# Two gated layers with experts: order of the merge's rounds, and choosing experts in two groups

## The chip, the cores and the metric

The kernel runs on one NeuronCore of one Trainium2 chip. The time is the device time of one execution in microseconds. The kernel before took 775.36 us (median of 3 runs, 775.06 to 776.37).

## The reference, cut to what matters

Input `x` is 16 batches of 128 rows of 256 values, all float32. Four sublayers follow each other, each behind a layer norm, each added to `x` with a tanh gate:

```python
x = x + tanh(g_xattn[0]) * L0_xattn(layernorm(x), k, bias, ctx, ctx)   # long convolution, gated, 8 heads
x = x + tanh(g_ffn[0])   * L0_ffn(layernorm(x), ...)                   # 32 experts, best 4 by logits + bias
x = x + tanh(g_xattn[1]) * L1_xattn(layernorm(x), ctx, mask)           # softmax(x ctx^T / 16, masked) ctx
x = x + tanh(g_ffn[1])   * L1_ffn(layernorm(x), ...)                   # 32 experts, up to 8 by threshold

# routing of the first:   logits = x @ gate_w.T + gate_b; top 4; softmax over the four
# routing of the second:  probs = softmax(x @ gate_weight.T); top 8; renormalise; cumulative sum;
#                         keep while cum < 0.8 (at least one); renormalise again
```

There are 2048 tokens, held as 16 tiles (`NT`) of 128 rows.

## The kernel before, in words

Each engine has one instruction stream that it takes in order; semaphores join them. The stages follow each other:

1. The convolution (to about 140 us), one step per head and tile.
2. `prepare(0)`, the first routing (about 131 to 184 us). TensorE turns the 16 normed tiles in eight groups of two (`all_transposes`), ScalarE and VectorE copy the groups in turns (`xa`, `xv`), and TensorE computes each group's logits two groups later; behind the last it runs seven wide matmuls of ones (`keep_warm(7)`, L889). VectorE copies its groups, computes the small parameters (validity of the mask, row homes, a bias), adds the router's bias, finds each tile's largest eight (`max`, L1375), takes them out (`match_replace`, L1397), compares to get the mask of chosen experts (`mask_e`, L1400), and from it the counts per expert (`n_e`, L1411, from a matmul, L973), unit tables and row searches. GpSimd's `ranks` counts each token's rank from the same mask.
3. `experts(0)` (to about 410 us): a pipelined loop over units of 128 rows: gather, two matmuls, scatter to `y_table`.
4. The merge (about 410 to 505 us). The 16 batches go as eight pairs q (`NQ` = 8). `pairs(w, (do, lag), ...)` calls `do(w - lag)` for the pairs that exist, in the order written, so each engine's order within round w is the order of that list. A pair goes through this chain:
   - SP loads its rows of `y_table`; GpSimd sums the four ranks (`sum_rows(2)`, `(1)`, `(0)`, L629).
   - TensorE computes the down bias (`bias`, L1122); VectorE adds it and the sum to X and takes mean and variance (`add_rows`, L1596, L1599, `spread_of` L1605, L1608). GpSimd forms scale and shift (`scales(1)`, L637 to L640).
   - ScalarE norms (`first`, L835); TensorE turns (`turn_x`, L1131); ScalarE copies (`turned_x`, L842); TensorE computes the scores (`scores`, L1141).
   - VectorE masks them and takes their maximum (`mask_scores`, L1635 to L1641); ScalarE the exponents (`exponent`, L848); TensorE turns them (`turn_attn`, L1149); ScalarE copies (`turned_attn`, L854); TensorE computes the readout (`readout`, L1157).
   - VectorE divides by the sum and adds the readout to X (`add_readout`, L1615, L1616, L1621), with mean and variance; GpSimd forms the second scale and shift (`scales(2)`, the same lines); ScalarE norms (`second`, L835); TensorE turns (`turn_route`, L1166); ScalarE copies (`turned_route`, L860); TensorE computes the logits of the second router (`route`, L1175), all into bank 0.
5. `prepare(1)`, the second routing (about 505 to 541 us). As the first, but VectorE first computes the probabilities with ScalarE's exponent between (L1367 to L1372, `lg` is the tile), and between `max` and `match_replace` the threshold: sum, reciprocal, seven additions in a row for the cumulative sum, a comparison and two combinations (L1382 to L1392), each waiting for the one in front through `link`.
6. `experts(1)` (to about 757 us) and the last addition and store (to 772.6 us).

SP's stream in the merge holds the loads of the second experts' weights, quarter by quarter, each behind a number of pairs added (3, 5 and 8), then a table write, the last quarter, and the table rows behind the second norms.

Of the kernel before, what the change touches and what calls it, by code (L numbers as in the profile page):

```python
# [5 lines left out]
def bass_flamingo_gated_two_layers_kernel(  # L6
# [22 lines left out]
    ALU = mybir.AluOpType  # L29
# [41 lines left out]
    with ctx:  # L71
# [150 lines left out]
        lg2 = lg[:, :, :].rearrange("p t e -> p (t e)")  # L222
# [218 lines left out]
        def _(pool):  # L441
# [103 lines left out]
            def ranks():  # L545

                s = N[0]
                pool.wait_ge(s["l"], 1)
# [98 lines left out]
            for w in range(-1, NQ + 2):  # L647
                pairs(w, (sum_rows(2), -1), (sum_rows(1), -1), (scales(1), 0), (scales(2), 2), (sum_rows(0), -1))
# [4 lines left out]
        def _(act):  # L653
# [73 lines left out]
            def prepare(m):  # L727
# [14 lines left out]
                act.wait_ge(s["e0"], 1)  # L742
                a.activation(lg2, lg2, ACT.Exp).then_inc(s["e1"], 1)
# [121 lines left out]
            for w in range(NQ + 3):  # L865
                pairs(w, (turned_attn, 2), (first, 1), (turned_route, 3), (turned_x, 1), (second, 2), (exponent, 1))
# [5 lines left out]
        def _(pe):  # L872
# [79 lines left out]
            def prepare(m):  # L952
# [217 lines left out]
            def route(q, p):  # L1170
                pe.wait_ge(N[1]["xa"], q + 1)
                for j in range(2):
                    b = 2 * q + j
                    for k in range(KB):
                        mm = t_.matmul(bank[0][:, b * NE:(b + 1) * NE], routT[p][:, k, j, :], rt[1][:, k * NE:(k + 1) * NE],  # L1175
                                       start=(k == 0), stop=(k == KB - 1))
# [9 lines left out]
        def _(dve):  # L1186
# [20 lines left out]
            def parameters():  # L1207
# [3 lines left out]

                v.tensor_reduce(octet[:, :], octets[:, :], AX.X, ALU.add)
# [132 lines left out]
            def prepare(m):  # L1345

                s, K = N[m], TOPK[m]
                if m == 0:
                    for n in range(1, NT // 2, 2):
                        dve.wait_ge(s["tr"], n + 1)  # L1350
                        v.tensor_copy(xT_all[:, :, 2 * n * P:2 * (n + 1) * P],
                                      bank[4 + n % 4][:, :].rearrange("p (k n) -> p k n", k=KB)).then_inc(s["xv"], 1)
                if m == 0:
                    parameters()
                dve.wait_ge(s["l"], NQ if m else 1)
                logits = bank[0][:, :].rearrange("p (t e) -> p t e", t=NT)
                values = routed[:, :, 0:NE]
                v.memset(routed[:, :, NE:], NONE[m])
                if m == 0:
                    for c in range(NCH):  # L1360
# [3 lines left out]
                    link(last)  # L1364
                else:

                    link(v.tensor_reduce(row1[:, :], logits, AX.X, ALU.max))  # L1367
                    v.tensor_tensor(lg[:, :, :], logits, over_k(row1[:, :], NE), ALU.subtract).then_inc(s["e0"], 1)
                    dve.wait_ge(s["e1"], 1)
                    link(v.tensor_reduce(row1[:, :], lg[:, :, :], AX.X, ALU.add))  # L1370
                    link(v.reciprocal(row2[:, :], row1[:, :]))
                    link(v.tensor_tensor(values, lg[:, :, :], over_k(row2[:, :], NE), ALU.mult))  # L1372

                for t in range(NT):
                    last = v.max(top[:, t, :], routed[:, t, 0:NE])  # L1375
                link(last)
                if m == 0:

                    link(v.memset(top[:, :, K:8], NONE[m]))
                else:  # L1380

                    link(v.tensor_reduce(row1[:, :], top[:, :, :], AX.X, ALU.add))  # L1382
                    link(v.tensor_scalar(row1[:, :], row1[:, :], 1e-12, None, ALU.max))
                    link(v.reciprocal(row2[:, :], row1[:, :]))
                    link(v.tensor_tensor(tcum[:, :, :], top[:, :, :], over_k(row2[:, :], K), ALU.mult))
                    for k in range(1, K):
                        link(v.tensor_tensor(tcum[:, :, k], tcum[:, :, k], tcum[:, :, k - 1], ALU.add))
                    v.memset(act_k[:, :, 0:1], 1.0)
                    link(v.tensor_scalar(act_k[:, :, 1:K], tcum[:, :, 0:K - 1], THRESHOLD, None, ALU.is_lt))

                    link(v.tensor_tensor(top[:, :, :], top[:, :, :], act_k[:, :, :], ALU.mult))
                    link(v.scalar_tensor_tensor(out=top[:, :, :], in0=act_k[:, :, :], scalar=NONE[m], in1=top[:, :, :],  # L1392
                                                op0=ALU.add, op1=ALU.add))


                for t in range(NT):
                    last = v.match_replace(taken[:, t, :], top[:, t, :], routed[:, t, :], GONE[m])  # L1397
                link(last)
# [244 lines left out]
            for w in range(NQ + 2):  # L1643
                pairs(w, (add_rows, 0), (add_readout, 2), (mask_scores, 1))
# [57 lines left out]
```

## Time and profile before

| what | us |
|---|---|
| median of 3 runs | 775.36 (775.06 to 776.37) |
| profiled execution, its own time | 774.35 |
| its span | 772.6 |
| PE, DVE, ACT, POOL busy | 608.2, 506.0, 241.1, 506.9 |
| mean granted TensorE clock | 0.921 |

The span is from the first to the last instruction of the profiled execution. PE is TensorE's matmuls and PEld its weight loads, DVE is VectorE, ACT is ScalarE, POOL is GpSimd, SP is the queue that only issues transfers. A busy sum over the whole span says little here: the stages have different limits. The granted clock is in shares of 2.4 GHz, 0.50 being 1.2 GHz.

### The profile page before, as it was taken

The page shows a single profiled execution, that of the slowest core. Times are in us where ns is not written, and L with a number is a line of the kernel's source. Part 1 is how long each engine was busy: PE and PEld are TensorE (multiplying, and loading weights), DVE is VectorE, ACT ScalarE, POOL GpSimd, SP SyncE. Part 2 cuts the span into 40 slices and gives each one's busy share as a digit, 9 for nine tenths or more (in the row PEclk, how much of TensorE's full clock was granted, in tenths as well). Part 3 has the DMA queues.
Part 4 walks back from the last instruction along what each step waited for, and adds up shares of the span by engine and source line. Part 5 has one row for each costly group of instructions (what it writes and reads, how often), then busy time and mean ns, then how long its engine had stood idle before and what let it go on. Part 6 is the DMA issues. An engine that isn't in the chain of part 4 may idle for free.

```text
span 772.6 us, 13938 instructions
## 1 busy us (share of the span) xinstructions
PE 608.2 (79%) x3096; PEld 465.4 (60%) x3097; DVE 506.0 (65%) x1523; ACT 241.1 (31%) x785; POOL 506.9 (66%) x497
## 2 busy tenths in 40 slices
PE   4989999676877788787774776677999999999920
PEld 1444554643766666666652555534799888888820
DVE  5999998596777877878851566266556555555212
ACT  4441120140533334334321454302343333333200
POOL 5889996043677777777764986102468888888750
PEclk9999999898999999999986599568999999999985
DMA  8990003553232322222327933741244444444448
GB/s 280 398 382 0 1 10 154 152 147 79 76 103 76 96 74 82 82 83 90 96 84 297 401 138 126 243 112 38 63 76 77 79 81 80 72 78 74 74 45 326
DMA packets 49522, 96.98 MB, mean 126 GB/s; under 512 B 16964, under 2 KB 38085, under 8 KB 47184
## 3 DMA queue, kind: packets, MB, share of 16 engines
q1 hardware_dynamic: 30256, 62.35, 23.2%
q0 software_dynamic: 19200, 34.21, 20.1%
q8 instruction: 14, 0.23, 0.1%
q14 instruction: 20, 0.16, 0.1%
q10 hardware_dynamic: 32, 0.02, 0.0%
HBM read 71.65 MB, written 32.01 MB: 134 GB/s over the span
## 4 chain that ended last, share of the span: by engine, by line
DVE 25%; PE 19%; issue 19%; POOL 14%; DMA 13%; DVEq 5%; ACT 3%; SPq 1%; POOLq 0%; ACTq 0%
DMA acc<-X,idx_y 5%; PE bank L1043 4%; DVE scratch L1557 3%; DVEq L302 2%; POOL X L582 2%; DMA X<-table,idx_x 2%; POOL fold L514 2%; PE bank L1069 2%; POOL acc L598 2%; DVE xn L1508 2%; DVE found L1511 2%; POOL X L507 2%; PE bank L1052 2%; DVE vT L1535 1%; DMA wts<-y_table 1%
## 5 line engine op out<-in xcount | busy, mean ns | idle before, releaser
L598 POOL DMA_INDIRECT acc<-X,idx_y x60 | 95.5, 1592 | 25.1 <-issue 13.1
L582 POOL DMA_INDIRECT scratch<-table,idx_x x80 | 83.7, 1046 | 32.4 <-issue 22.1
L595 POOL DMA_INDIRECT y_table<-scratch,idx_y x80 | 80.6, 1008 | 28.0 <-issue 16.5
L902 PE MATMUL bank<-scratch,toep 128*128 128x512 f32 x192 | 88.7, 608 | 5.2 <-POOL scratch L498 2.5
L1043 PE MATMUL bank<-wts,scratch 128*128 x480 | 85.0, 330 | 2.2 <-issue 1.6
L1052 PE MATMUL bank<-wts,scratch 128*128 x320 | 81.9, 384 | 0.0
L582 POOL DMA_INDIRECT X<-table,idx_x x60 | 62.8, 1046 | 28.7 <-issue 14.9
L1043 PEld LDWEIGHTS bank<-wts,scratch 128*128 128x128 f32 x480 | 77.3, 190 | 7.0 <-issue 6.9
L902 PEld LDWEIGHTS bank<-scratch,toep 128*128 128x128 f32 x192 | 34.9, 193 | 48.3 <-issue 34.0
L1052 PEld LDWEIGHTS bank<-wts,scratch 128*128 128x128 f32 x320 | 55.9, 193 | 5.6
L1069 PE MATMUL bank<-wts,scratch 96*128 x240 | 56.7, 379 | 0.2 <-issue 0.2
L1018 PE MATMUL bank<-big,toep 128*128 x160 | 27.9, 297 | 28.3 <-DVE scratch L1516 18.3
L788 ACT ACTIVATE vT<-fold 128x256 f32<-128x256 f32 x40 | 16.7, 416 | 106.2 <-DVE fold L1525 106.2
L1557 DVE TENSOR_SCALAR X<-bank,X 128x256 f32<-128x256 f32 x60 | 26.3, 480 | 34.1 <-PE bank L1069 34.1
L1018 PEld LDWEIGHTS bank<-big,toep 128*128 128x128 f32 x160 | 21.2, 189 | 43.1 <-issue 43.0
L1069 PEld LDWEIGHTS bank<-wts,scratch 96*128 96x128 f32 x240 | 43.2, 190 | 5.2 <-issue 0.4
L776 ACT ACTIVATE X<-X (+1 forms) x120 | 24.6, 205 | 68.8 <-DMA X<-table,idx_x 67.1
L1497 DVE TENSOR_SCALAR toep<-iota_f,base,starts 16x128 f32<-16x128 f32 x80 | 26.5, 391 | 27.3 <-issue 27.3
L1074 PE MATMUL bank<-wts,mixed 128*128 x160 | 42.3, 389 | 0.0
L1298 DVE TENSOR_TENSOR prod<-bank,cols 128x512 f32<-128x512 f32 x64 | 40.9, 679 | 0.3 <-PE bank L902 0.3
L1013 PEld LDWEIGHTS bank<-big,scratch 128*128 128x128 f32 x240 | 32.1, 196 | 11.0 <-issue 9.8
L1013 PE MATMUL bank<-big,scratch 128*128 x240 | 33.2, 282 | 6.4 <-DVE scratch L1492 5.2
(258 smaller groups left out, 1353.5 us busy)
## 6 DMA issues: line engine op xcount, KB each, us to landing
wts<-in_experts SPq DMA_DIRECT2D x4, 3072.0 KB, 20.5
wts<-in_experts SPq DMA_DIRECT2D x4, 2560.0 KB, 9.4
wts<-y_table SPq DMA_DIRECT2D x8, 1024.0 KB, 13.0
table<-big SPq DMA_DIRECT2D x8, 512.0 KB, 3.1
cols<-in_ctx_cols SPq DMA_DIRECT2D x4, 512.0 KB, 8.4
big<-in_ctx_rows SPq DMA_DIRECT2D x4, 512.0 KB, 9.3
wts<-rev SPq DMA_DIRECT2D x4, 512.0 KB, 10.2
acc<-no_row SPq DMA_DIRECT2D x1, 2048.0 KB
```

Source lines behind the costliest of these rows:

```text
L582: g.indirect_dma_start(out=xt[:, p, t, :], out_offset=None, in_=table[m], in_offset=bass.IndirectOffsetOnAxis(ap=idx_x[:, p, t:t + 1], axi ...
L595: g.indirect_dma_start(out=y_table, out_offset=to, in_=y[:, p, t, :], in_offset=None, bounds_check=end, oob_is_err=False).then_inc(s[f"sc{ ...
L598: g.indirect_dma_start(out=acc[t], out_offset=to, in_=y[:, p, t, :], in_offset=None, bounds_check=end, oob_is_err=False, compute_op=ALU.add)\
L902: mm = t_.matmul(bank[n][:, :], toep[:, p, (lh - k) * P:(lh - k + 1) * P], kv[:, p, k, half * 512:(half + 1) * 512], start=(k == 0), stop= ...
L1013: mm = t_.matmul(bank[1][:, t * WT:(t + 1) * WT], marks_2[:, p, t, u, :], big[:, ds(e[n] * WT, WT)], start=(u == 0), stop=(u == 1))
L1018: mm = t_.matmul(bank[1][:, t * WT:(t + 1) * WT], marks[:, p, t, :], big[:, ds(e[t] * WT, WT)], start=True, stop=True)
L1043: mm = t_.matmul(bank[2 + p][:, t * 2 * P:t * 2 * P + 2 * I], xT_2[:, p, t * KB + k, u, :], wts[:, ds(e[n] * width + k * 2 * I, 2 * I)], s ...
L1052: mm = t_.matmul(dst, xT[:, p, (t * KB + k) * P:(t * KB + k + 1) * P], wts[:, ds(e[t] * width + k * 2 * I, 2 * I)], start=False, stop=(k = ...
L1069: mm = t_.matmul(bank[6 + p][:, t * D:(t + 1) * D], hT_2[0:I, p, t, u, :], wts[0:I, ds(e[n] * width + 4 * I, D)], start=(u == 0), stop=(u ...
L1074: mm = t_.matmul(bank[6 + p][:, t * D:(t + 1) * D], hT[0:I, p, t, :], wts[0:I, ds(e[t] * width + 4 * I, D)], start=True, stop=True)
L1298: v.tensor_tensor(prod[:, lh, half * 512:(half + 1) * 512].rearrange("p (n j) -> p n j", j=G), bank[n][:, :].rearrange("p (n j) -> p n j", ...
L1557: last = v.tensor_scalar(y[:, p, t, :], bank[6 + p][:, t * D:(t + 1) * D], wt_rows[:, ds(2 * v_ + t, 1)], None, ALU.mult)
```

## The change

Four edits, all in the order of work:

- First routing: the logits are reported in two halves (`l` is raised behind the fourth group and behind the last). VectorE computes `validity` and `parameters` between its copies, and adds the bias, finds the largest and takes them in two groups of eight tiles, the first group's bias and `max` ahead of the last copy.
- Merge, GpSimd: `scales(1)` stands at the head of a round and `scales(2)` at its end. ScalarE: the second norm stands at the head and is a round later; VectorE: the mask of pair w-1 stands ahead of the readout's addition of pair w-2. TensorE: `turn_route` stands behind `turn_x`, and `route` behind `scores`.
- Merge, last round: ScalarE computes the exponent of the first twelve tiles' logits between the last second norm and its turned copy. The logits of the last four tiles go to bank 1.
- Second routing: probabilities, `max`, threshold and `match_replace` run for twelve tiles and then for four.

```diff
 # GpSimd, ranks(): waits for both halves of the logits
-                pool.wait_ge(s["l"], 1)
+                pool.wait_ge(s["l"], 2)
 # GpSimd, merge
-                pairs(w, (sum_rows(2), -1), (sum_rows(1), -1), (scales(1), 0), (scales(2), 2), (sum_rows(0), -1))
+                pairs(w, (scales(1), 0), (sum_rows(2), -1), (sum_rows(1), -1), (sum_rows(0), -1), (scales(2), 2))
 # ScalarE, prepare(m)
-                act.wait_ge(s["e0"], 1)
-                a.activation(lg2, lg2, ACT.Exp).then_inc(s["e1"], 1)
+                of = slice(NT - 4 if m else 0, NT)
+                act.wait_ge(s["e0"], m + 1)
+                a.activation(lg[:, of, :], lg[:, of, :], ACT.Exp).then_inc(s["e1"], 1)
 # ScalarE, merge, rounds 0 to NQ + 2
-                pairs(w, (turned_attn, 2), (first, 1), (turned_route, 3), (turned_x, 1), (second, 2), (exponent, 1))
+                if w == NQ + 2:
+                    second(NQ - 1, 1)
+                    act.wait_ge(N[1]["e0"], 1)
+                    a.activation(lg[:, 0:NT - 4, :], lg[:, 0:NT - 4, :], ACT.Exp).then_inc(N[1]["e1"], 1)
+                    turned_route(NQ - 1, 1)
+                    continue
+                pairs(w, (second, 3), (turned_attn, 2), (first, 1), (turned_x, 1), (turned_route, 3), (exponent, 1))
 # TensorE, first routing
-                    all_transposes(s, logits)
+                    all_transposes(s, lambda n: logits(n).then_inc(s["l"], 1) if n == NQ // 2 - 1 else logits(n))
 # TensorE, route()
                 pe.wait_ge(N[1]["xa"], q + 1)
+                if 2 * q >= NT - 4:
+                    pe.wait_ge(C["add"], NQ)
...
-                        mm = t_.matmul(bank[0][:, b * NE:(b + 1) * NE], ...
+                        mm = t_.matmul(bank[0 if b < NT - 4 else 1][:, b * NE:(b + 1) * NE], ...
 # TensorE, merge
-                pairs(w, (turn_attn, 2), (turn_route, 3), (readout, 2), (turn_x, 1), (route, 3), (scores, 1), (bias, -1))
+                pairs(w, (turn_attn, 2), (readout, 2), (turn_x, 1), (turn_route, 3), (scores, 1), (route, 3), (bias, -1))
 # VectorE, parameters() is cut in two: validity() holds its wait and the first two instructions
 # VectorE, prepare(m), new
+                def probabilities(of):
+                    count = of.stop - of.start
+                    logits = bank[0 if of.start == 0 else 1][:, of.start * NE:of.stop * NE]...
+                    dve.wait_ge(s["l"], of.stop // 2)
+                    ...
+                    link(v.tensor_reduce(row1[:, of], logits, AX.X, ALU.max))
+                    v.tensor_tensor(lg[:, of, :], logits, over(row1, NE), ALU.subtract).then_inc(s["e0"], 1)
+                    dve.wait_ge(s["e1"], 1 if of.start == 0 else 2)
+                    link(v.tensor_reduce(row1[:, of], lg[:, of, :], AX.X, ALU.add))
+                    link(v.reciprocal(row2[:, of], row1[:, of]))
+                    link(v.tensor_tensor(values[:, of, :], lg[:, of, :], over(row2, NE), ALU.mult))
+                # highest(of), keep_to_threshold(of), take(of): the same instructions as before on tiles of
+                # turned(n): waits for tr n + 1, copies group n; biased(n): waits for l n + 1, adds the
+                # bias to eight tiles (two banks), then highest() of them
+                if m == 0:
+                    first, second = slice(0, NT // 2), slice(NT // 2, NT)
+                    turned(1)
+                    validity()
+                    turned(3)
+                    parameters()
+                    turned(5)
+                    v.memset(routed[:, :, NE:], NONE[m])
+                    biased(0)
+                    turned(7)
+                    link(v.memset(top[:, first, K:8], NONE[m]))
+                    take(first)
+                    biased(1)
+                    link(v.memset(top[:, second, K:8], NONE[m]))
+                    take(second)
+                else:
+                    v.memset(routed[:, :, NE:], NONE[m])
+                    for of in (slice(0, NT - 4), slice(NT - 4, NT)):
+                        probabilities(of)
+                        highest(of)
+                        keep_to_threshold(of)
+                        take(of)
 # VectorE, merge
-                pairs(w, (add_rows, 0), (add_readout, 2), (mask_scores, 1))
+                pairs(w, (add_rows, 0), (mask_scores, 1), (add_readout, 2))
```

## Rows read from the trace of the kernel before

**Rows 1.** Merge by stretch: busy us (instructions) of each engine, granted clock, DMA share, GB/s.

```profile
426.00:442.00 16.00, 12.29 (x38) 8.83 (x38) 8.49 (x25) 7.17 (x15) 14.49 (x22) 0.50 1.03 413
442.00:458.00 16.00, 10.52 (x69) 8.40 (x68) 11.78 (x36) 8.81 (x25) 13.99 (x23) 1.00 0.52 206
...
474.00:506.00 32.00, 21.02 (x91) 18.24 (x92) 10.63 (x37) 12.64 (x33) 6.29 (x17) 0.64 0.74 241
```

**Rows 2.** Timeline of VectorE, first routing: start, us, line, operation, [idle before <- releaser].

```profile
150.35 0.69 DVE L1351 COPY scratch<-bank 128x512 f32<-128x512 f32 x1 [2.94 <-PE bank L948]
...
153.01 0.69 DVE L1351 COPY scratch<-bank 128x512 f32<-128x512 f32 x1 [1.97 <-PE bank L948]
153.61 2.28 DVE L1209 TENSOR_REDUCE valid<-mask_u 128x16 f32<-128x2048 uint8 x1
...
157.72 1.59 DVE L1375 MAX8 top<-scratch 128x8 f32<-128x32 f32 x16
...
162.37 0.69 DVE L1400 TENSOR_TENSOR skipv<-scratch 128x512 f32<-128x512 f32 x1
```

**Rows 3.** Timeline of TensorE in the first routing.

```profile
152.81 2.10 PE L962 MATMUL bank<-rt,scratch 128*128 128x128 f32 x16
...
154.75 6.17 PE L889 MATMUL bank<-ones 128*128 128x512 f32 x14
...
163.11 1.12 PE L973 MATMUL bank<-skipv,ones 128*128 128x512 f32 x2 [2.19 <-DVE skipv L1400]
```

**Rows 4.** Chain of waits, first routing: start, us, what.

```profile
165.77 0.61 DVE n_e L1411
```

**Rows 5.** Timeline of the merge, all engines, warm rounds.

```profile
444.98 0.88 DVE L1621 SCALAR_TENSOR_TENSOR X<-bank,rinv,X 128x256 f32<-128x256 f32 x2
...
447.01 0.22 POOL L637 TENSOR_SCALAR var_e<-mv 128x2 f32<-128x2 f32 x1 [0.56 <-DVE mv L1608]
...
448.58 4.54 POOL L629 TENSOR_TENSOR wts<-wts 128x512 f32<-128x512 f32 x3
448.65 1.09 ACT L835 ACTIVATE big<-X,shift,rstd 128x256 f32<-128x256 f32 x2 [2.81 <-POOL shift L640]
...
451.04 0.38 ACT L854 ACTIVATE scratch<-bank 128x256 f32<-128x256 f32 x1 [0.53 <-PE bank L1149]
...
451.79 0.16 DVE L1616 TENSOR_TENSOR rinv<-rinv,valid_t 128x2 f32<-128x2 f32 x1
...
453.15 0.60 ACT L842 ACTIVATE scratch<-bank 128x512 f32<-128x512 f32 x1 [0.26 <-PE bank L1131]
...
455.04 0.42 DVE L1635 SCALAR_TENSOR_TENSOR scratch<-mask_u,bank 128x256 f32<-128x256 uint8 x1 [0.37 <-PE bank L1141]
...
456.02 0.68 DVE L1596 TENSOR_TENSOR X<-X,bank 128x512 f32<-128x512 f32 x1
```

**Rows 6.** Timeline of the merge, its first rounds, slow clock.

```profile
421.20 0.25 DVE L1608 BATCH_NORM_AGGREGATE mv<-stats 128x2 f32<-128x6 f32 x2
421.91 2.61 POOL L629 TENSOR_TENSOR wts<-wts 128x512 f32<-128x512 f32 x2 [2.33 <-DMA wts<-y_table]
...
424.61 0.24 POOL L637 TENSOR_SCALAR var_e<-mv 128x2 f32<-128x2 f32 x1
...
428.61 0.60 ACT L842 ACTIVATE scratch<-bank 128x512 f32<-128x512 f32 x1 [1.21 <-PE bank L1131]
...
431.37 0.42 DVE L1635 SCALAR_TENSOR_TENSOR scratch<-mask_u,bank 128x256 f32<-128x256 uint8 x1 [2.01 <-PE bank L1141]
...
434.17 0.38 ACT L854 ACTIVATE scratch<-bank 128x256 f32<-128x256 f32 x1 [0.78 <-PE bank L1149]
...
437.57 0.60 ACT L842 ACTIVATE scratch<-bank 128x512 f32<-128x512 f32 x1 [2.04 <-PE bank L1131]
```

**Rows 7.** Timeline around the end of the merge and the second routing.

```profile
498.98 0.22 POOL L637 TENSOR_SCALAR var_e<-mv 128x2 f32<-128x2 f32 x1 [7.98 <-DVE mv L1608]
...
505.58 0.17 DVE L1358 MEMSET scratch<- 128x128 f32 x1 [6.68 <-PE bank L1175]
...
517.52 0.69 DVE L1400 TENSOR_TENSOR skipv<-scratch 128x512 f32<-128x512 f32 x1
```

More of the change, by code:

```diff
@@ L1205, in constants, with validity @@
                 v.tensor_copy(tile_f[:, :], tile_i[:, :])
-            def parameters():
+            def validity():
                 dve.wait_ge(s_par2, 16 * 7)
@@ L1210, in parameters @@
                 v.tensor_scalar(valid_t[:, :], valid[:, :], tg[:, 1:2], None, ALU.mult).then_inc(s_valid, 1)
+            def parameters():
                 v.tensor_reduce(octet[:, :], octets[:, :], AX.X, ALU.add)
@@ L1347, in prepare @@
                 s, K = N[m], TOPK[m]
[L1348 to L1356, printed above, removed]
@@ L1357, in prepare @@
-                values = routed[:, :, 0:NE]
-                v.memset(routed[:, :, NE:], NONE[m])
-                if m == 0:
-                    for c in range(NCH):
+                values = routed[:, :, 0:NE]
+                def probabilities(of):
+                    count = of.stop - of.start
+                    logits = bank[0 if of.start == 0 else 1][:, of.start * NE:of.stop * NE].rearrange("p (t e) -> p t e", t=count)
+                    dve.wait_ge(s["l"], of.stop // 2)
+                    over = lambda a, k: a[:, of].unsqueeze(2).to_broadcast([P, count, k])
+                    link(v.tensor_reduce(row1[:, of], logits, AX.X, ALU.max))
[4 more added lines that the diff above has]
+                    link(v.tensor_tensor(values[:, of, :], lg[:, of, :], over(row2, NE), ALU.mult))
@@ new lines, in highest, with keep_to_threshold @@
+                def highest(of):
+                    for t in range(of.start, of.stop):
+                        last = v.max(top[:, t, :], routed[:, t, 0:NE])
+                    link(last)
+                def keep_to_threshold(of):
+                    count = of.stop - of.start
+                    link(v.tensor_reduce(row1[:, of], top[:, of, :], AX.X, ALU.add))
+                    link(v.tensor_scalar(row1[:, of], row1[:, of], 1e-12, None, ALU.max))
+                    link(v.reciprocal(row2[:, of], row1[:, of]))
+                    link(v.tensor_tensor(tcum[:, of, :], top[:, of, :], row2[:, of].unsqueeze(2).to_broadcast([P, count, K]),
+                                         ALU.mult))
+                    for k in range(1, K):
+                        link(v.tensor_tensor(tcum[:, of, k], tcum[:, of, k], tcum[:, of, k - 1], ALU.add))
+                    v.memset(act_k[:, of, 0:1], 1.0)
+                    link(v.tensor_scalar(act_k[:, of, 1:K], tcum[:, of, 0:K - 1], THRESHOLD, None, ALU.is_lt))
+                    link(v.tensor_tensor(top[:, of, :], top[:, of, :], act_k[:, of, :], ALU.mult))
+                    link(v.scalar_tensor_tensor(out=top[:, of, :], in0=act_k[:, of, :], scalar=NONE[m], in1=top[:, of, :],
+                                                op0=ALU.add, op1=ALU.add))
@@ new lines, in take, with turned, biased @@
+                def take(of):
+                    for t in range(of.start, of.stop):
+                        last = v.match_replace(taken[:, t, :], top[:, t, :], routed[:, t, :], GONE[m])
+                    link(last)
+                def turned(n):
+                    dve.wait_ge(s["tr"], n + 1)
+                    v.tensor_copy(xT_all[:, :, 2 * n * P:2 * (n + 1) * P],
+                                  bank[4 + n % 4][:, :].rearrange("p (k n) -> p k n", k=KB)).then_inc(s["xv"], 1)
+                def biased(n):
+                    dve.wait_ge(s["l"], n + 1)
+                    for c in range(2 * n, 2 * n + 2):
@@ L1364, in prepare @@
                     link(last)
-                else:
[L1367 to L1393, printed above, removed]
@@ L1396, in prepare @@
[L1396 to L1398 removed]
+                    highest(slice(n * NT // 2, (n + 1) * NT // 2))
+                if m == 0:
[13 more added lines that the diff above has]
+                    take(second)
+                else:
+                    v.memset(routed[:, :, NE:], NONE[m])
[4 more added lines that the diff above has]
+                        take(of)
```

3 lines of the change are left out of this document (1 added, 2 removed).

## The prediction

> **What bounds the kernel now.** I read the chain of waits first: it runs through short instructions of all engines, in the routing stages and the merge one after the other, so what counts there is latency, not an engine's load. Then the stretches of the merge with their granted clock [rows 1], the timeline of the first routing [rows 2 to 4], one warm round of the merge [rows 5], its first rounds [rows 6] and its end [rows 7]. To be seen in them: in the first routing the last turned tile is copied at 153.01 and 2.28 us of mask validity stand behind it, ahead of all choosing of experts [rows 2]. In the merge, masks 0 and 3 stand at 431.37 and 455.04 [rows 5, 6], 7.9 us per round. GpSimd fills such a round: three sums 4.54 us [rows 5], and twice a scaling of 1.64 us (447.01 to 448.65), 7.8 in all. From the second norm of pair 1 to that of pair 7 (447.01 to 498.98 [rows 5, 7]) a round takes 8.66, because the last ones, with TensorE at 1.2 GHz much of the time (mean granted clock 0.64 in 474 to 506 [rows 1]), are bound by latency.
>
> **Part 1, first routing (gain).** VectorE idles 2.94 and 1.97 us ahead of its last two copies [rows 2], and by the pattern some 3 ahead of the second. Validity (2.28 + 0.25 us) and the small parameters (about 0.7) fit in these holes, and biasing and max of the first eight tiles (0.4 + half of 1.59) in the last: its logits are ready when TensorE has done the fourth of eight groups, about 150, and the work ends at 152.5, ahead of the last turn at 153.0. Cost nothing; were a hole missing, 0.8 us. After the copy ends (153.70) there remain: taking the first eight. Memset and 16 takes run from 159.31 to 162.37 [rows 2], 3.06; half is 1.5, to 155.2. Its cover for the logits holds: the last ones end at 154.91 [rows 3]. Then bias 0.45, max 0.8, take 1.5: 158.2 instead of 162.37, so 4.15 us earlier. What is late next: TensorE's warm-keeping matmuls, issued behind the logits, run to 154.75 + 6.17 = 160.92 [rows 3], and the count of marks (1.12 us) stands behind them: ready at 162.04. VectorE would want it 4.15 before 165.77 [rows 4], at 161.62. So the stage gains 165.77 - 162.07 = **3.7 us** (bounds 1.5, if the eight tiles' work pushes the last copy or the counting matmul starts later; 4.15 if nothing waits). The search matmuls behind the count start 2.3 earlier and have slack to the next thing that they feed. SP's load of X behind the moved rows is issued at 168.5 as before, ahead of the weights' table write, which would now be at 174: it shares a few hundred ns of queue, hidden behind the warm-keeping matmuls ahead of the first search.
>
> **Part 2, the merge (loss).** Follow one dependence through the new orders. ScalarE begins round w with the second norm of pair w-3; it needs GpSimd's scaling of that pair, which needs VectorE's addition of its readout, and that now stands behind the mask of pair w-2. The mask of w-2 needs scores, these need the turned x, and this needs the first norm, which stands on ScalarE behind the second norm of pair w-4. So each second norm waits for the one in front through nearly a whole round, and nothing in it can run ahead: behind the waiting second norm on ScalarE are queued the attention copy, the first norm, both copies of turned tiles and the exponent, and TensorE and VectorE wait for those. The loop with TensorE at 2.4 GHz, start to start [rows 5]: scaling to second norm 447.01 to 448.65, 1.64; second norm 1.09; attention copy to x copy, with the readout and first norm between, 451.04 to 453.15, 2.11; x copy to mask 453.15 to 455.04, 1.89; mask until VectorE is free 455.04 to 456.02, 0.98; two small instructions of the reciprocal 0.3 (the second is 0.16); readout's addition to scaling 444.98 to 447.01, 2.03. Sum **10.0 us**. At 1.2 GHz [rows 6]: 434.17 to 437.57 is 3.40 and 428.61 to 431.37 is 2.76, so 12.2, and up to 0.3 more as the route's turn now stands ahead of the scores: 12.5. The old loop had the second norm behind the x copy and the readout's addition ahead of the mask, so most of this was side by side.
>
> The clock: 1.0 in 442 to 458 and 0.50 in 426 to 442 [rows 1], though TensorE was busier in the latter. In the new order TensorE stands idle from the turn of the attention (right behind the exponent) to the readout: 2.36 + 1.64 + 1.09 + 0.4, less 1.3 for exponent and turn, some 4 us each round, where the old round has 2.6. The 474 to 506 stretch has such holes, and lost its clock for most of it. So I take a round nearer to the slow end, **11.8 us**, bounds 10.0 and 12.5.
>
> [...] Doubling the readout, turn and scores alone would make the slow loop some 12.9 us, and the cold bound below 2.5 us more; the sum goes by the rows.
>
> Where it starts: the first scaling of pair 0 no longer stands behind sums that wait for a transfer; rows arrive at 421.9. The statistics of pair 0 end at 421.45, so it starts at 421.55 instead of 424.61 [rows 6]. But the sums of pair 1 now come behind it, 423.2 to 427.2, and the mask of pair 0 behind the addition that needs them (1.8 us): 429.0 instead of 431.37. Then on the slow clock, mask to attention copy 2.80, copy to copy 3.40, copy to mask 2.76: the mask of pair 1 at 438.0, and its own 0.98 + 0.3 + 2.03 later pair 0's readout is added: 441.3. GpSimd is then in the sums of pair 3: statistics of pair 2 end at 436.75, scaling to 438.4, sums to 442.7. So pair 0's second scaling is at 442.75 (447.01 was pair 1's). Six rounds: 442.75 + 6 x 11.8 = 513.55 for pair 6. Pair 7 has no mask ahead: 1.64 + 1.09 + (attention copy to addition, 1.68 warm, some 2.6 slow) + 2.03, some 7.1: 520.65 instead of 498.98, **+21.7 us**. With bounds: 10.0 gives 509.2 (+10.2), 12.5 gives 525.1 (+26.1).
>
> GpSimd's own round, with the first scaling at the head, now waits for VectorE's addition, but ends 8.5 us behind a scaling, below 10.0, and costs nothing; were the loop shorter than 8.5, that would be the bound. The expert loads of SP wait for additions that come some 16 us later, but the last (issue about 502, 10 more to land) is there before the second experts need it; nothing.
>
> **Part 3, second routing.** From the last scaling to the mask of chosen experts is 498.98 to 517.52 [rows 7], 18.5. Of the 11.94 behind 505.58 some 4.5 go by the tile, the rest is a row of short instructions whose time hardly falls with the width. New: max and subtraction of 12 tiles are done while the scaling runs, but their exponent stands on ScalarE behind the last second norm: ready at 1.64 + 1.09 + 0.6 = 3.35. From there the rest of twelve tiles 8.3 (to 11.6), and four tiles with the row of short ones again 6.2: 17.8. Gain **0.7 us**, bounds -1 and +2.5. The exponent in that place lies beside the last turn on TensorE (about 1.1).
>
> **Sum** against the profiled execution: its time is 774.35 (span 772.6 and 1.75 around it), which is 1.0 under the median 775.36. -3.7 + 21.7 - 0.7 = +17.3: 791.65 there, **792.6** on the median. The warm bound: -3.7 + 10.2 - 0.7 = +5.8, 781.2. The cold one: +21.7, 797.1. Experts' stages are the same code.
>
> **Rivals.**
> A. The whole merge warm: rounds of 10.0. For: the old middle rounds had clock 1.0 with holes of 2.6 us. Against: holes of 4 us now, and the 0.50 of 426 to 442. Time 781.
> B. The whole merge slow: 12.5. For: the last old rounds and the early ones. Against: in the slow state TensorE is busy most of a round, and the old trace got its clock back after such stretches. Time 797.
> C, the other side: the loop does not close, since the second norm's scaling is ready by the time that ScalarE is through the exponent, as the later round is there to give. Then GpSimd's 7.9 bounds all rounds, the last ones too: 442.75 + 6 x 7.9 + 6.4 = 496.6, -2.4, and with the routings -6.8: 768.5. It decides where the loop is under 7.9; for it speaks that in the old order a later first norm was the one that closed the loop, and that the mask of the pair behind needs nothing of the readout in front. Against it: ScalarE, VectorE and GpSimd each take their instructions in order, and the terms above are whole pieces of the trace and sum to 10.0 without a hole between.
> D. The first routing gains nothing (a hole too short, the count late) and the merge is as forecast: 796.
>
> **Chances.** Forecast (rounds of 10.8 to 12.2) 0.50; A 0.17; B 0.20; C 0.05; D 0.08. A measurement tells 0.2% (1.6 us) from no change. Faster 0.04, same 0.02 (C half true), slower 0.94. Range 780 to 798, which takes in A and B.
>
> **What would show it.** Masks of scores from the third pair on 10 to 12.5 us apart, not 7.9. ScalarE idle ahead of each second norm some 3 us, released by GpSimd's shift, and the attention copy right behind it. GpSimd idle 2 us or more a round, on VectorE's statistics. First comparison for the mask of experts at 158.2, count of marks at 162.0. Between the last scaling and the second such comparison 17.8. Granted clock in the merge 0.5 to 0.75. Wrong would be: rounds of about 8, or ScalarE not waiting at the second norm.

## The result, and the profile after

The changed kernel took 793.18 us (median of 4 runs, 789.91 to 794.81) against 775.87 before in the same comparison: ratio 1.0217, 95% interval 1.018 to 1.0254, slower by some 17 us. Its profiled execution has a span of 793.1 against 772.6, so the profiled pair differs by 20.5: the changed kernel's is the slowest of its four executions, and the one of the kernel before lies a little under its median.

Where the 20.5 us of the two spans lie, stage by stage, each border being one instruction that both traces have:

| stretch | before | after | difference |
|---|---|---|---|
| start to the last normed tile | 143.1 | 144.5 | +1.4 |
| to the first gather of the first experts | 44.0 | 41.3 | -2.7 |
| first experts, to the first load of `y_table` rows | 223.0 | 225.5 | +2.5 |
| merge, to the last second scaling | 88.9 | 110.0 | **+21.2** |
| second routing, to the first gather | 45.7 | 44.0 | -1.7 |
| second experts and store | 227.9 | 227.7 | -0.2 |

These are single executions, so a difference of 1 or 2 us in one stage isn't certain.

One round of the merge, timeline of ScalarE in the changed kernel (start, us, line, operation, and in brackets the idle time before it and what released it). It answers to [rows 5].

```profile
464.63 0.40 ACT L848 ACTIVATE scratch<-scratch,smax 128x128 f32<-128x128 f32 x1 [1.72 <-DVE smax L1674]
...
468.58 1.09 ACT L835 ACTIVATE big<-X,shift,rstd 128x256 f32<-128x256 f32 x2 [3.06 <-POOL shift L639]
469.58 0.36 ACT L854 ACTIVATE scratch<-bank 128x256 f32<-128x256 f32 x1
469.84 1.08 ACT L835 ACTIVATE toep<-X,shift,rstd 128x256 f32<-128x256 f32 x2
472.96 0.60 ACT L842 ACTIVATE scratch<-bank 128x512 f32<-128x512 f32 x1 [2.04 <-PE bank L1137]
...
480.78 1.09 ACT L835 ACTIVATE big<-X,shift,rstd 128x256 f32<-128x256 f32 x2 [3.07 <-POOL shift L639]
```

The second norm (the L835 that writes `big`) stands idle 3.06 us until GpSimd's shift is there, and the attention copy (L854) and the first norm come directly behind it, already late. 468.58 to 480.78 is one of the longer rounds, 12.2 us; they alternate with rounds of 11.3. What GpSimd and VectorE did in the same round:

```profile
463.52 0.42 DVE L1668 SCALAR_TENSOR_TENSOR scratch<-mask_u,bank 128x256 f32<-128x256 uint8 x1 [5.59 <-PE bank L1147]
...
464.51 0.16 DVE L1648 RECIPROCAL rinv<-psum_row 128x2 f32<-128x2 f32 x1
...
464.90 0.88 DVE L1654 SCALAR_TENSOR_TENSOR X<-bank,rinv,X 128x256 f32<-128x256 f32 x2
...
466.94 0.22 POOL L636 TENSOR_SCALAR var_e<-mv 128x2 f32<-128x2 f32 x1 [3.39 <-DVE mv L1641]
```

The mask (L1668) waits 5.59 us for scores; the readout's addition follows 1.4 behind it with no wait of its own, since TensorE had the readout done by 460.8; the scaling starts 2.04 behind that, and GpSimd had been idle 3.39. Scaling to second norm: 466.94 to 468.58, 1.64. These are five of the seven terms of the sum: 0.99 from mask to reciprocal (0.98 in the sum), 0.4 for the reciprocal's two instructions (0.3 estimated), 2.04, 1.64, and 1.00 from second norm to attention copy (1.09 counted). The other two are attention copy to x copy, 3.38 here (469.58 to 472.96), and x copy to mask, 2.76 (the next mask starts at 475.72). Together they are the 12.2 us from mask to mask.

Waits of the merge grouped by who waited for whom, 440 to 520 in the changed kernel, whose merge lasts longer (total us, times, longest):

```profile
DVE scratch L1668 <- PE bank L1147: 39.3, 6, 8.2
POOL var_e L636 <- DVE mv L1641: 36.8, 10, 9.9
...
PE bank L1163 <- ACT scratch L854: 30.6, 7, 6.7
ACT big L835 <- POOL shift L639: 24.2, 7, 5.7
```

and 440 to 500 in the kernel before:

```profile
POOL var_e L637 <- DVE mv L1608: 21.6, 7, 8.0
...
ACT big L835 <- POOL shift L640: 17.6, 7, 2.8
...
DVE scratch L1635 <- PE bank L1141: 6.4, 7, 2.3
```

The mask's wait for scores went from 6.4 to 39.3 us in all. In the changed kernel VectorE, GpSimd, TensorE and ScalarE all have long waits, and none of them is busy for more than 36 of the 60 us from 440 to 500. That fits a chain that closes on itself, but doesn't show it: the kernel before also has waits of 21.6 and 17.6 us in its table. Stretches of TensorE's clock (columns as in [rows 1]), changed kernel:

```profile
458.00:462.00 4.00, 3.29 (x11) 2.83 (x12) 0.00 (x0) 1.96 (x5) 3.72 (x6) 0.57 0.89 358
462.00:466.00 4.00, 3.63 (x25) 2.71 (x23) 2.31 (x8) 1.75 (x6) 1.47 (x2) 1.00 0.58 246
466.00:470.00 4.00, 0.02 (x2) 0.01 (x1) 3.07 (x10) 1.42 (x4) 2.04 (x6) 0.84 0.00 0
470.00:474.00 4.00, 4.00 (x14) 3.31 (x15) 0.00 (x0) 1.71 (x4) 3.74 (x6) 0.50 0.02 4
```

After the idle 4 us (466 to 470) the readout and the turns run at 1.2 GHz (0.50), and the clock is back at 2.4 GHz by the scores or behind them.

The first routing, VectorE in the changed kernel, answering to [rows 2]:

```profile
145.03 2.28 DVE L1217 TENSOR_REDUCE valid<-mask_u 128x16 f32<-128x2048 uint8 x1
...
152.40 0.69 DVE L1398 COPY scratch<-bank 128x512 f32<-128x512 f32 x1 [2.91 <-PE bank L954]
153.07 0.17 DVE L1417 MEMSET scratch<- 128x128 f32 x1
...
153.61 0.84 DVE L1373 MAX8 top<-scratch 128x8 f32<-128x32 f32 x8
155.13 0.69 DVE L1398 COPY scratch<-bank 128x512 f32<-128x512 f32 x1 [0.68 <-PE bank L954]
...
160.41 0.69 DVE L1433 TENSOR_TENSOR skipv<-scratch 128x512 f32<-128x512 f32 x1
```

The mask's validity (L1217) now stands ahead of the second copy, and the largest values of the first eight tiles are found (L1373) ahead of the last copy, which still waits 0.68: both cost nothing, as forecast.

### The profile page after: what moved, and what is told of

It is laid out like the page before. It is cut to its first block, busy times and chain, and to the rows that moved or that the text cites. A ratio compares the mean times of both kernels' runs of the same rounds, so it can differ in the third digit from the quotient of the medians.

```text
span 793.1 us, 13965 instructions
## 1 busy us (share of the span) xinstructions
PE 617.4 (78%) x3096; PEld 474.3 (60%) x3097; DVE 505.0 (64%) x1544; ACT 241.7 (30%) x786; POOL 504.3 (64%) x497
## 3 DMA queue, kind: packets, MB, share of 16 engines
q1 hardware_dynamic: 30256, 62.35, 22.6%
## 4 chain that ended last, share of the span: by engine, by line
PE 28%; DVE 23%; issue 16%; POOL 14%; DMA 11%; DVEq 5%; ACT 2%; SPq 0%; POOLq 0%; ACTq 0%
PE bank L1049 7%; DMA acc<-X,idx_y 4%; PE bank L1075 4%; DVE scratch L1590 2%; PE bank L1058 2%; POOL fold L513 2%; DVEq L301 2%; POOL wts L628 2%; DMA X<-table,idx_x 2%; PE bank L1033 2%; DVE xn L1541 2%; DVE found L1544 2%; PE bank L1019 2%; PE bank L1163 2%; POOL X L506 2%
## 5 line engine op out<-in xcount | busy, mean ns | idle before, releaser
L1049 PE MATMUL bank<-wts,scratch 128*128 x480 | 85.0, 331 | 2.3 <-issue 1.8
L1058 PE MATMUL bank<-wts,scratch 128*128 x320 | 85.2, 396 | 0.0
L1049 PEld LDWEIGHTS bank<-wts,scratch 128*128 128x128 f32 x480 | 77.3, 190 | 7.1 <-issue 7.0
L1058 PEld LDWEIGHTS bank<-wts,scratch 128*128 128x128 f32 x320 | 57.7, 199 | 6.2
L1075 PE MATMUL bank<-wts,scratch 96*128 x240 | 58.4, 388 | 0.2 <-issue 0.2
L1024 PEld LDWEIGHTS bank<-big,toep 128*128 128x128 f32 x160 | 21.6, 192 | 52.5 <-issue 52.2
L1080 PE MATMUL bank<-wts,mixed 128*128 x160 | 41.3, 381 | 0.0
L1163 PE MATMUL bank<-wts,scratch 128*128 128x256 f32 x32 | 15.7, 641 | 31.0 <-ACT scratch L854 31.0
L1019 PEld LDWEIGHTS bank<-big,scratch 128*128 128x128 f32 x240 | 32.0, 195 | 10.9 <-issue 9.7
```

The lines of the kernel that those rows point to most:

```text
L1019: mm = t_.matmul(bank[1][:, t * WT:(t + 1) * WT], marks_2[:, p, t, u, :], big[:, ds(e[n] * WT, WT)], start=(u == 0), stop=(u == 1))
L1024: mm = t_.matmul(bank[1][:, t * WT:(t + 1) * WT], marks[:, p, t, :], big[:, ds(e[t] * WT, WT)], start=True, stop=True)
L1049: mm = t_.matmul(bank[2 + p][:, t * 2 * P:t * 2 * P + 2 * I], xT_2[:, p, t * KB + k, u, :], wts[:, ds(e[n] * width + k * 2 * I, 2 * I)], s ...
L1058: mm = t_.matmul(dst, xT[:, p, (t * KB + k) * P:(t * KB + k + 1) * P], wts[:, ds(e[t] * width + k * 2 * I, 2 * I)], start=False, stop=(k = ...
L1075: mm = t_.matmul(bank[6 + p][:, t * D:(t + 1) * D], hT_2[0:I, p, t, u, :], wts[0:I, ds(e[n] * width + 4 * I, D)], start=(u == 0), stop=(u ...
L1080: mm = t_.matmul(bank[6 + p][:, t * D:(t + 1) * D], hT[0:I, p, t, :], wts[0:I, ds(e[t] * width + 4 * I, D)], start=True, stop=True)
```

## Experiments

One theory on the loss is the **loop** (second norm, attention copy, first norm, scores, mask, readout's addition, scaling, next second norm), with TensorE's clock as its second part. Against it stand single causes: the late second norm alone, the early mask alone, or the grouped routings.

**The merge alone, and the routings alone.**

```diff
 # merge_only: kernel before, with the four pairs(...) lines of the changed one
 # routings_only: changed kernel, with the four pairs(...) lines of before, and in the last round
-                    second(NQ - 1, 1)
```

> The kernel before with the four new orders of the merge and nothing of the routings. Loop theory: each second norm waits for the one in front through mask, readout's addition and scaling, a round is 10.0 us with TensorE at 2.4 GHz and 12.5 at 1.2, so the masks of scores stand 11 to 12 us apart from the third pair on and the time is 20 to 23 us above the kernel before (ratio 1.026 to 1.030). Rival, the loss lies in the grouped routings: the merge gives a few us back or nothing, ratio 0.99 to 1.005.

> The new routings with the old orders of the merge; the exponent of the first twelve tiles stands ahead of ScalarE's last turned copy, as in the changed kernel. By the traces of before and after the first routing gives 2.7 us to the first gather and the second 1.7 to its first gather: 3.5 to 4.5 us faster, ratio 0.994 to 0.9955. Rival: experts of the first layer took 2.5 us longer in the changed kernel's profile; if an earlier start costs that (and it is no variation of that run), only 1 to 2 us are left, ratio 0.998.

Measured: merge alone 1.0272 (1.023 to 1.0314); masks of the fourth to eighth pair 462.38, 473.88, 485.17, 497.20, 508.48, so 11.3 to 12.0 apart. Routings alone: 0.9963 (0.9944 to 0.9981), 2.9 us faster. The whole loss is the merge's. The routings gave less than the stages' 4.4 us; the last experiment below comes back to it.

**Which of the two moves closes the loop.**

```diff
 # mask_ahead_old_second: routings_only, and VectorE
-                pairs(w, (add_rows, 0), (add_readout, 2), (mask_scores, 1))
+                pairs(w, (add_rows, 0), (mask_scores, 1), (add_readout, 2))
 # readout_first: changed kernel, with VectorE's line of before
```

> The new routings, the merge in its old orders but for VectorE, which masks pair w-1 ahead of the readout of pair w-2. Loop theory: with the old place of the second norm (ahead of the exponent) the loop is mask, readout's addition, scaling, second norm, exponent, turn, attention copy, first norm, x copy, scores: 0.98 + 0.3 + 2.03 + 1.64 + 1.09 + 0.87 + 0.5 + 2.11 + 1.89 = 11.4 us warm and 13.8 slow, so longer than in the changed kernel: masks 12 to 14 us apart and 20 to 35 us above the kernel before (ratio 1.026 to 1.045). Rival, the later second norm made the loss and the mask ahead helps: masks 8 us apart, ratio below 1.

> The changed kernel, but VectorE adds the readout of pair w-2 ahead of the mask of pair w-1, as before; the second norm stays at the head of ScalarE's round. Loop theory: the loop falls apart in two of 6.4 us (second norm, attention copy, readout's addition, scaling) and about 7 us (copies, scores, mask, exponent, second norm); GpSimd's 7.8 us bound the rounds, ScalarE no longer waits 3 us at each second norm. The last pair's readout is added some 7 to 9 us earlier than in the kernel before; with the routings 8 to 12 us faster than before, ratio 0.985 to 0.99. Rival, the late second norm on ScalarE is by itself the cost, since copies and the first norm wait behind it: rounds stay above 10 us and the ratio above 1.01.

The mask ahead with the old second norm: ratio 1.0382 (1.0343 to 1.0422), masks 479.39, 492.46, 505.81, 520.33, 13.1 to 14.5 apart. ScalarE in it:

```profile
484.45 1.09 ACT L835 ACTIVATE big<-X,shift,rstd 128x256 f32<-128x256 f32 x2 [7.88 <-POOL shift L639]
485.44 0.39 ACT L848 ACTIVATE scratch<-scratch,smax 128x128 f32<-128x128 f32 x1
```

7.88 us idle ahead of the second norm, with the exponent behind it: the longer loop, as worked out. So the mask ahead is what adds the loss: this kernel and the routings alone differ in it only, 1.0382 against 0.9963. That the changed kernel is less slow than this one fits its shorter loop, but its orders of ScalarE, GpSimd and TensorE differ all three from this one's. The readout first gave 0.9991 (0.9957 to 1.0025): no loss, but not the gain that I expected, so the half of the theory that said "then GpSimd's 7.8 us bound" fell: masks were 9.1 us apart on the mean. The rival, that the late second norm is by itself the cost (above 1.01), fell too. GpSimd and ScalarE there:

```profile
457.72 3.95 POOL L628 TENSOR_TENSOR wts<-wts 128x512 f32<-128x512 f32 x3
461.76 0.22 POOL L636 TENSOR_SCALAR var_e<-mv 128x2 f32<-128x2 f32 x1
...
463.69 1.09 ACT L835 ACTIVATE big<-X,shift,rstd 128x256 f32<-128x256 f32 x2 [2.42 <-POOL shift L639]
...
474.25 0.24 POOL L636 TENSOR_SCALAR var_e<-mv 128x2 f32<-128x2 f32 x1 [3.27 <-DVE mv L1641]
```

The second scaling (461.76) has no wait in front: it stood behind the three sums, though VectorE's statistics for it were ready at 458.3, and ScalarE waited 2.42 for it. Later GpSimd itself idles 3.27 at the head of a round for VectorE's addition. That is another loop, over two rounds. Its test puts GpSimd's order back:

```diff
 # readout_first_old_pool: readout_first, and GpSimd
-                pairs(w, (scales(1), 0), (sum_rows(2), -1), (sum_rows(1), -1), (sum_rows(0), -1), (scales(2), 2))
+                pairs(w, (sum_rows(2), -1), (sum_rows(1), -1), (scales(1), 0), (scales(2), 2), (sum_rows(0), -1))
```

> As readout_first (second norm at the head of ScalarE's round, readout's addition ahead of the mask), but GpSimd in its order of before: two sums, first scaling, second scaling, last sum. Theory on why readout_first gained nothing: there the second scaling stood behind all three sums, and the sums behind a first scaling that waits for VectorE's additions, a loop over two rounds of 1.64 + 4.4 + 1.64 + 1.09 + 4.0 + 0.98 + 1.8 = 15.6 us warm and 17.7 slow (measured 18.1 for two). With the scaling ahead of the last sum and two sums ahead of the first scaling that loop is gone, GpSimd's 7.8 us bound: 7.8 to 8.3 per round on the mean, ratio 0.986 to 0.991. Rival, ScalarE's queue behind the late second norm is what costs: as readout_first, 9.0 to 9.6 per round and ratio 0.996 to 1.002.

Measured 0.9876 (0.9848 to 0.9904), masks 444.98 to 485.58 in five rounds, 8.1 each. Against the routings alone (0.9963) the later second norm helps, once neither the mask nor the sums stand in its way (TensorE's new order is in it too and was not undone alone, nor were GpSimd's order and the mask's place undone without the other).

**The loop opened, the mask still ahead.** If the loop is the cause, the mask ahead can stay where the second norm has a round's time for its scaling.

```diff
 # second_behind_exp: changed kernel; ScalarE
-                pairs(w, (second, 3), (turned_attn, 2), (first, 1), (turned_x, 1), (turned_route, 3), (exponent, 1))
+                pairs(w, (turned_attn, 2), (first, 1), (turned_x, 1), (turned_route, 4), (exponent, 1), (second, 3))
 # TensorE (both run one round more)
-                pairs(w, (turn_attn, 2), (readout, 2), (turn_x, 1), (turn_route, 3), (scores, 1), (route, 3), (bias, -1))
+                pairs(w, (turn_attn, 2), (readout, 2), (turn_x, 1), (turn_route, 4), (scores, 1), (route, 4), (bias, -1))
```

> The changed kernel with the mask still ahead of the readout's addition, but ScalarE's second norm of pair w-3 behind the exponent of pair w-1, and the route's turn, copy and logits a round later still (one more round). Loop theory: the scaling has a whole round of its own, nothing waits for it, the remaining loop (mask, exponent, second norm, attention copy, x copy, scores) is about 7 us, so GpSimd's 7.8 us bound again; with the routings 7 to 12 us faster than the kernel before, ratio 0.985 to 0.991. Rival, a mask ahead of the readout is by itself the cost: rounds above 10 us, ratio above 1.01.

Measured 0.9847 (0.9795 to 0.9899), 763.32 us: the lowest median of the study, 12 us below the kernel before, though its interval takes in the 0.9876 above. ScalarE, VectorE and GpSimd of one round:

```profile
456.66 0.39 DVE L1667 SCALAR_TENSOR_TENSOR scratch<-mask_u,bank 128x256 f32<-128x256 uint8 x1
...
458.50 3.96 POOL L628 TENSOR_TENSOR wts<-wts 128x512 f32<-128x512 f32 x3
458.52 1.08 ACT L835 ACTIVATE big<-X,shift,rstd 128x256 f32<-128x256 f32 x2
...
459.51 0.36 ACT L854 ACTIVATE scratch<-bank 128x256 f32<-128x256 f32 x1
...
462.57 0.71 DVE L1631 TENSOR_TENSOR X<-X,wts 128x512 f32<-128x512 f32 x1 [2.05 <-POOL wts L628]
...
464.27 0.39 DVE L1667 SCALAR_TENSOR_TENSOR scratch<-mask_u,bank 128x256 f32<-128x256 uint8 x1
```

Neither the second norm (458.52) nor the mask waits now; VectorE waits for GpSimd's sums instead (2.05), and masks are 7.6 us apart: GpSimd bounds. The merge took 79.2 us from the first load to the last second scaling, against 88.9 before and 110.0 changed. So an early mask isn't a cost by itself.

**The loop's own terms.** One term doubled, and the clock taken out.

```diff
 # after_scale_twice: changed kernel, scales(n)
-                    chain(g.tensor_tensor(rstd[:, of], var_e[:, of], minus_half[:, 0:2], ALU.pow))
+                    for _ in range(n):
+                        chain(g.tensor_tensor(rstd[:, of], var_e[:, of], minus_half[:, 0:2], ALU.pow))
 # after_warm: changed kernel, behind turn_attn's last transpose
+                for _ in range(10):
+                    t_.matmul(bank[0][:, (NT - 4) * NE:NT * NE], ones[:, :], ones[:, :], start=True, stop=True)
```

> The changed kernel with GpSimd's power of the second scaling computed twice in a row (0.71 us and 0.09 between), the first scaling as it was. Loop theory: the scaling lies in the loop of every round, so each of eight pairs costs 0.8 us more: 5.6 to 6.4 us, ratio 1.029 to 1.031. Rival, GpSimd idles 2 to 9 us ahead of each second scaling and has room: nothing, ratio 1.022.

> The changed kernel with ten more matmuls of 128 columns (some 2.2 us at 2.4 GHz, 4.4 at 1.2) on TensorE in each round, between the turn of the attention and the readout, where it stands idle 4 us; their result is read by nobody. Clock theory: of the 11.7 us between two masks in the changed kernel 1.7 are the lower clock after the idle 4 us; with the hole filled the clock stays up and a round is 10.1 to 10.5, the merge 7 to 9 us shorter, ratio 1.010 to 1.014 against the kernel before. Rival, the clock costs nothing or stays down: rounds 11.7 or more, ratio 1.022 to 1.03.

Scaling longer by 0.8: ratio 1.0321 (1.028 to 1.0362), 0.0104 or 8 us above the changed kernel, where 5.6 to 6.4 were expected. GpSimd has idle time ahead of the scaling:

```profile
480.16 0.22 POOL L636 TENSOR_SCALAR var_e<-mv 128x2 f32<-128x2 f32 x1 [4.98 <-DVE mv L1642]
480.46 1.47 POOL L638 TENSOR_TENSOR rstd<-var_e,minus_half 128x2 f32<-128x2 f32 x2
```

It idles 4.98 us ahead of a scaling and still every 0.8 us shows in the time: a term of a loop, not of an engine's load. A round was 12.7 against 11.7 (450.83 to 514.49 in five; in the changed kernel 452.24 to 510.67), so 0.2 more than the term; TensorE's hole is longer by it as well, which may cost some clock (not tried apart). In the profiles the merge, to the start of the last second scaling, is 6.3 us longer (116.3 against 110.0), and the second routing, in which the last of the eight doubled terms falls, 1.0.

The hole filled in part: ratio 1.0108 (1.0073 to 1.0142), some 8 us faster than the changed kernel, with more work. Below are the stretch 440 to 500 in the changed kernel (first line; the granted clock is the third number from the end), then ScalarE and TensorE in this one, and last the same stretch in this one:

```profile
440.00:500.00 60.00, 36.08 (x166) 29.64 (x164) 25.57 (x80) 21.18 (x51) 32.84 (x55) 0.72 0.32 123
```

```profile
475.17 1.09 ACT L835 ACTIVATE big<-X,shift,rstd 128x256 f32<-128x256 f32 x2 [3.07 <-POOL shift L639]
476.16 0.36 ACT L854 ACTIVATE scratch<-bank 128x256 f32<-128x256 f32 x1
...
478.25 0.60 ACT L842 ACTIVATE scratch<-bank 128x512 f32<-128x512 f32 x1 [0.74 <-PE bank L1137]
```

```profile
472.43 2.40 PE L1158 MATMUL bank<-ones 128*128 128x128 f32 x20
476.58 1.13 PE L1165 MATMUL bank<-wts,scratch 128*128 128x256 f32 x4 [1.76 <-ACT scratch L854]
```

```profile
440.00:500.00 60.00, 42.54 (x285) 36.27 (x286) 27.11 (x84) 25.06 (x62) 31.70 (x57) 0.94 0.35 126
```

Attention copy to x copy is 2.09 us (476.16 to 478.25) where it was 3.38 (469.58 to 472.96), the wait for the shift is the same 3.07, and the masks stand 10.15 us apart on the mean of five rounds (449.59 to 500.35). That is near the warm sum of the prediction, 10.0. TensorE still idles 1.76 us ahead of the readout, where it was 3.98, and the granted clock is 0.94 instead of 0.72. In the profiles the merge is 7.6 us shorter than in the changed kernel (102.5 against 110.0).

**The first routing's pieces.**

```diff
 # routing0_only: kernel before with the first routing's groups; merge and second routing as before
 # opened_count_early: second_behind_exp, and TensorE in prepare(m)
-                keep_warm(7)
+                keep_warm(7 if m else 3)
```

> The kernel before with the first routing in two groups of eight tiles alone; the merge and the second routing as before. Theory: 2.7 us earlier at the first gather, of which the first units of the experts give back 0 to 2.5 where TensorE's clock is lower there (in profiles of kernels with this routing the first eight gathers took 14.0 us twice and 15.5 five times): 0.5 to 2.7 us faster, ratio 0.9965 to 0.9995, with the second routing's 1.0 to 1.7 us making up the 0.9963 of both. Rival, the give-back was chance: the full 2.7 to 3.7 us, ratio 0.9955 or less.

> The opened merge (second norm behind the exponent, the mask ahead) with three in place of seven warm-keeping matmuls ahead of the first routing's count of marks. Theory: the count no longer stands behind them, counts per expert are read 0.4 to 0.8 us sooner after the last normed tile than the 19.4 of the changed kernel, ratio 0.983 to 0.986 as the merge has it. Rival: the clock falls in the hole, the search matmuls behind the count and the first units of the experts take 1 to 2 us longer, ratio 0.986 to 0.988.

The first routing alone: 0.9983 (0.9963 to 1.0003), in the forecast band: 1.3 us, no change clear of noise, where its stage gives 2.8 in this run's profile. The first experts' eighty gathers tell where it went, by their starts behind the first one: in both profiles with the old first routing the ninth stands at 14.0 us and the 73rd at 184.2 or 184.3. In ten profiles with the new one the ninth stands at 14.0 twice (the 73rd at 183.6 and 184.8) and at 15.4 or 15.5 eight times (the 73rd at 187.0 to 187.3). The stretch from the first gather to the ninth, in the kernel before (first line) and in the changed one:

```profile
187.08:201.12 14.04, 10.21 (x55) 7.24 (x54) 9.03 (x33) 5.78 (x19) 8.27 (x9) 1.00 0.29 78
185.81:201.31 15.50, 11.48 (x55) 8.46 (x54) 9.03 (x33) 5.88 (x19) 8.26 (x8) 0.89 0.25 70
```

The granted clock of this stretch is 1.00 in all four profiles with 14.0 and 0.89 in all eight with 15.4 or 15.5. So the gain is given back in the experts: 1.4 us of it in the first eight gathers, with a lower clock there, and as much again by the 73rd. That the new routing causes this, rather than where its end falls, stays open: the same code up to that point showed both. The two profiles of the new routing with 14.0 (`second_behind_exp` and `after_warm`) are also the two in which the clock was back sooner in the routing itself: the last copy ended 9.8 and 10.0 us behind the last normed tile, against 10.9 to 11.3 in the eight others.

Fewer warm-keeping matmuls: 0.9853 (0.9804 to 0.9902), no different from 0.9847. From the comparison for the marks to reading the counts it took 3.33 us, as in the kernel before, against 3.53 in the changed one. The warm-keeping matmuls had cost 0.2 us, not the 0.45 of the prediction, and nothing that the time shows.

## Why the prediction was right, and where not

The forecast was 792.6 and the measured median 793.2, 17.3 us slower in both. By its steps:

- **The loop.** Forecast: 10.0 warm, 12.5 slow, taken as 11.8; measured 11.7 on the mean of five rounds, the warm end 10.15 with the hole filled. The second norm's wait, forecast at some 3 us, is 3.06. Each of two changes alone took the loss away: the mask back behind the readout's addition (0.9991), or the second norm put behind the exponent (0.9847). A term made longer by 0.8 made the round longer by 1.0.
- **Its start and end.** The last second scaling stands 110.0 us behind the first load of rows, against 88.9: +21.2 where the sum said +21.7. From pair 0's second scaling (443.53) to pair 6's (514.08) it is 11.76 a round where 11.8 was taken, and pair 7's follows 7.3 later, where 7.1 was taken.
- **The clock.** TensorE's hole was 4 us as reckoned, and the clock was lost in it (0.72 on the mean of 440 to 500); filling part of it gave 8 us of the 21 back.
- **First routing: a term mis-sized.** 3.7 us forecast at the reading of the counts; from the last normed tile it is 22.6 before and 19.4 after, 3.2, and 2.7 at the first gather. The last copy waited a little longer for TensorE (it ended 11.3 instead of 10.6 behind the last normed tile), since the turned groups ran at 1.2 GHz one logits group longer. This term differs from run to run: the same code gave 4.5 and 4.7 at the reading of the counts in the two profiles whose clock was back earlier, more than the upper bound of 4.15, since the last copy ended 0.6 to 0.8 sooner there than in the kernel before.
- **"Experts' stages are the same code": a missed term.** The first experts took 2.5 us longer in the profile. The code is the same, but the runs show 14.0 or 15.4 us for its first eight gathers, with a granted clock of 1.00 or 0.89.
- **Second routing.** 0.7 forecast, 1.0 at the comparison (18.54 to 17.53), and 1.7 at the first gather. The bounds held; the additional 0.7 lies behind the comparison and was not looked into.
- **Start of the kernel.** 1.4 us of the span's difference lie ahead of every edit and are variation.

In the profiled pair two misses (first routing 1.0 less, first experts 2.5 more) and two favourable ones (merge 0.5 less, second routing 1.0 more) leave 2.0 over, and with the start of the kernel the pair is 3.2 above the forecast 17.3. That the medians meet it to 0.1 us is therefore in part luck; what the runs bear out is the merge's term.

Rivals A (all warm) and B (all slow) were the ends between which it came out. C, that the loop does not close, is excluded for this order by rounds of 11.7 and waits of 3.06, and comes true in the opened one, where its figure of 7.9 per round is 7.6. D, the merge as forecast and nothing from the first routing, is the hardest to tell from the forecast: the routing's own stage did gain (2.7 at the first gather), but alone it gave 1.3 us with an interval that takes in nothing. My own expectation on `readout_first` failed for the reason for which C had looked possible: I bounded the rounds by GpSimd's busy time without following what its new order puts in front of the second scaling.

## What to carry to other kernels

In a software pipeline of in-order engines, after each reordering follow each instruction to the one of the same kind a round later, through the queues as well as the data; if the way closes, the sum of its pieces is the round, whatever the engines' loads. Don't put an instruction that waits for another engine ahead of work which the other engines wait for; giving it a round more only helps if that round's work doesn't stand in front of what it waits for. And look at the clock behind an idle hole of TensorE: in this kernel 4 us idle in each round cost twice, since what came behind ran at 1.2 GHz, and filling part of the hole gave 8 us back.

## What the runs showed of the hardware

- Ten matmuls a round in TensorE's idle time, 2.4 us of work that nobody needs, made the kernel 8 us faster; the granted clock of 440 to 500 rose from 0.72 to 0.94 with them.
- The pipelined loop of the first experts has two paces with the same instructions: eight gathers in 21.2 us, or in 22.2 where the granted clock of that stretch is 0.92 instead of 1.00 (in the changed kernel 243.40 to 264.60 and 221.18 to 243.40), and 14.0 or 15.4 at its start. A gain of 2.8 us ahead of this loop came out as 1.3 in the time.
- The lower clock cost this pipeline less than a doubling, since copies and waits stand between the matmuls: attention copy to x copy is 2.09 us with the hole filled and 3.38 in the changed kernel, 1.6 times, and the changed kernel's longer rounds were 12.2, not the 12.9 that the prediction reckons from doubling TensorE's pieces. The matmuls alone do nearly double: eight of the first routing's logits matmuls took 2.08 us at 1.2 GHz and 1.06 at 2.4 GHz in the changed kernel. The Trainium skill (TensorE: Matmul & The Clock Gate, Part 1) has back-to-back matmuls of 128 columns at 106.7 ns on the slow clock and 55.6 ns on the fast one. The ratio agrees, 1.9 there and 2.0 here; the durations don't compare, as these matmuls are float32.
